# A 16-state scan of which the second direction is taken by channel chunk, three states at a time, with every third scan input made by TensorE

**Profile.** How to read it: one execution, slowest core, us unless ns; L and a number is a source line. 1 busy time by engine, 2 the same in 40 slices (tenths; PEclk the granted TensorE clock), 3 DMA queues, 4 the chain that set the end, 5 groups by cost and what they waited for, 6 DMA issues and landing times. The chain is left out here.

```text
span 358.9 us, 6140 instructions; the slowest of 8 cores (355.8 to 359.1 us)
## 1 busy us (share of the span) xinstructions
PE 299.6 (83%) x2468; PEld 175.8 (49%) x2468; DVE 203.2 (57%) x320; ACT 121.9 (34%) x265; POOL 83.5 (23%) x70
## 2 busy tenths in 40 slices
PE   1799999966987967888789999999999949779983
PEld 1684478633433523444477354554544425646562
DVE  4999966899999999999956212211121111010113
ACT  1111153789998765866204300000100000000013
POOL 1000003025789986666621000000000000000000
PEclk9999999955999999999999999999999978998998
DMA  7999500899999070320209999999999999999970
GB/s 182 331 329 246 117 2 0 271 312 338 348 341 344 22 265 2 131 66 2 66 0 290 338 308 325 343 342 342 347 345 341 339 349 336 322 330 342 341 265 25
DMA packets 12324, 86.89 MB, mean 242 GB/s; under 512 B 1612, under 2 KB 2364, under 8 KB 3912
## 3 DMA queue, kind: packets, MB, share of 16 engines
q1 hardware_dynamic: 12140, 86.39, 73.5%
q10 hardware_dynamic: 156, 0.11, 0.1%
HBM read 86.27 MB, written 0.22 MB: 241 GB/s over the span
## 5 line engine op out<-in xcount | busy, mean ns | idle before, releaser
L946 POOL TENSOR_TENSOR flow<-flow,c_row 128x864 f32<-128x864 f32 x29 | 58.5, 2016 | 27.9 <-DVE flow L1073 26.5
L1073 DVE TENSOR_TENSOR_SCAN flow<-decay,psum 128x864 f32<-128x864 f32 x32 | 62.5, 1953 | 1.1
L647 PE MATMUL psum<-flow,ident 128*128 128x432 f32 x116 | 51.3, 566 | 8.3 <-POOL flow L946 7.9
L1517 ACT ACTIVATE mix_flat<-psum 128x192 f32<-128x192 f32 x16 | 5.3, 331 | 138.2 <-PE psum L1457 138.2
L1561 DVE TENSOR_TENSOR mix_flat<-psum,owner 128x288 f32<-128x288 f32 x16 | 7.3, 457 | 76.1 <-PE psum L1465 76.1
L856 ACT ACTIVATE decay<-first_late,a_neg 128x280 f32<-128x280 f32 x96 | 43.6, 522 | 12.5 <-DVE flow L1073 8.6
L647 PEld LDWEIGHTS psum<-flow,ident 128*128 128x128 f32 x116 | 21.0, 199 | 25.7 <-issue 13.4
L1543 DVE COPY rows<-psum 128x384 f32<-128x384 f32 x16 | 8.9, 558 | 39.7 <-PE psum L1162 36.9
L1162 PE MATMUL psum<-early_slots,xs_flat 128*16 128x384 f32 x252 | 31.4, 488 | 0.0
L1465 PE MATMUL psum<-mix_flat 128*72 128x192 f32 x128 | 24.7, 337 | 7.2 <-ACT mix_flat L1517 7.2
L1457 PE MATMUL psum<-early_slots,rows 128*32 128x192 f32 x504 | 27.4, 343 | 3.8 <-DMA early_slots<-in_experts 3.8
(11 more groups left out here) (227 smaller groups left out, 422.1 us busy)
## 6 DMA issues: line engine op xcount, KB each, us to landing
early_slots<-in_experts SPq DMA_DIRECT2D x42, 1152.0 KB, 29.4
late_slots<-in_experts SPq DMA_DIRECT2D x11, 1152.0 KB, 24.4
middle_slot<-in_experts SPq DMA_DIRECT2D x6, 1152.0 KB, 28.9
early_slots<-in_x_rest SPq DMA_DIRECT2D x3, 1512.0 KB, 18.6
w_slot<-in_experts SPq DMA_DIRECT2D x2, 1152.0 KB, 35.9
late_slots<-in_experts SPq DMA_DIRECT2D x2, 768.0 KB, 36.2
early_slots<-in_x_rest SPq DMA_DIRECT2D x2, 756.0 KB, 18.3
pack<-in_pack SPq DMA_DIRECT2D x1, 1201.5 KB
```

Of the source, the lines that this page charges most:

```text
L647: last = nc.tensor.matmul(bank(mem, Y_BANK[d] + a, HALF), mem.ident, half(flow(u), a), start=n == 0, stop=n == NS - 1, skip_group_check=True)
L946: nc.gpsimd.tensor_tensor(chunks(flow(u)), chunks(flow(u)), mem.c_row[u % C_ROWS].unsqueeze(1).broadcast_to([128, CH, T]), ALU.mult).then_ ...
L1073: nc.vector.tensor_tensor_scan(tile[:, order], mem.decay[u % DECAYS][:, order], in_psum()[:, order], 0.0, ALU.mult, ALU.add).then_inc(scan ...
```

**Timings so far.**

| | busy, us | share of the span |
|---|---|---|
| PE (TensorE) | 299.6 | 83% |
| DVE (VectorE) | 203.2 | 57% |
| ACT (ScalarE) | 121.9 | 34% |
| POOL (GpSimd) | 83.5 | 23% |
| span of the profiled core | 358.9 | time of that execution: 362.12 |

**Reference program.**

```python
def step(hst, inp):
    u_t, dt_t, B_t, C_t = inp
    dA = jnp.exp(dt_t[:, :, None] * A)
    hst = hst * dA + (dt_t * u_t)[:, :, None] * B_t[:, None, :]
    y = jnp.einsum('bdn,bn->bd', hst, C_t)
    return (hst, y)
...
y = jnp.swapaxes(ys, 0, 1) + u * D
y = y * jax.nn.silu(z)
return y @ out_w.T
...
fwd_out = _mamba(h, ...)
bwd_out = _mamba(h[:, ::-1], ...)[:, ::-1]
```

**Modification.** From unit 17 on (before: from unit 29) a unit is one channel chunk with three states, so 15 states make five groups of three units (c = 0, 1, 2). The input of the third unit of each group is a TensorE product instead of a VectorE multiplication: dt*u of the last chunk is transposed once in three blocks of tokens, ScalarE makes diagonal matrices out of the identity and the transposed B values (nine small activations a group), and one product per block and bank gives dt*u times B. The C rows of the second direction's states 1 to 15 are no longer spread by TensorE and copied by ScalarE: C is written to DRAM once and read back with a broadcast, three rows at a time. The B rows are spread for three states at once. The ring of scan outputs has three tiles from unit 20 on (before: from 24). Gate and output order at the end of the mixer, and the size of the early part of an expert load, change too.

```diff
-FIRST_PART = W2_COLS // 2
+FIRST_PART = 3 * T
+BLOCKS = ((0, 96), (96, 224), (224, T))
...
-WHOLE_UNITS = 2 * NS - CH
-ROWS = [*range(27), 29, 27, 30, 28, 31]
-SHORT_RING = 24
+WHOLE_UNITS = NS + 1
+THREES = (2 * NS - WHOLE_UNITS) // CH
+SHORT_RING = 20
 OUTPUT_UNITS = tuple(range(NS + 2, 2 * NS - 2)) + (NS + 4, NS + 7, NS + 10, NS + 12)
-SKIP_UNITS = {8: (0, 0), 10: (0, 1), NS + 4: (1, 0), NS + 6: (1, 1)}
+SKIP_UNITS = {8: ((0, 0),), 10: ((0, 1),), NS: ((1, 0), (1, 1))}
...
+        def states(t):
+            return range(WHOLE_UNITS - NS + CH * t, WHOLE_UNITS - NS + CH * (t + 1))
...
+            return (mem.u[0], mem.c_rows, mem.last_c)[c_place(t)]
+        def c_place(t):
+            return 0 if t == 0 else 2 - t % 2
...
-        def in_psum():
-            return mem.psum[:, IN_BANK * BANK:IN_BANK * BANK + W]
+        def in_psum(u=0):
+            at = B_BANK if u >= WHOLE_UNITS and three(u)[1] == 1 else IN_BANK
+            return mem.psum[:, at * BANK:at * BANK + W]
...
+                def load_c(t):
+                    first = states(t)[0]
+                    src = w["c_kept"][first:first + CH].rearrange("n t -> (n t)").unsqueeze(0).broadcast_to([128, W])
+                    sp.dma_start(c_rows(t), src).then_inc(c_loaded[c_place(t)], 16)
+                sp.wait_ge(lazy_freed, lazy("xd", 1, 0) + 1)
+                sp.dma_start(w["c_kept"], mem.xd[1][NS:BC]).then_inc(c_saved, 16)
+                sp.wait_ge(c_saved, 16)
+                sp.wait_ge(y_added, 11)
+                load_c(0)
                 sp.wait_ge(lazy_made, len(LAZY))
                 for pair in range(EARLY, EARLY + MIDDLE):
                     load_pair(sp, mem, w, pair, loaded)
+                sp.wait_ge(z_made, WHOLE_UNITS)
+                load_c(1)
+                sp.wait_ge(y_added, WHOLE_UNITS + CH - 1)
+                load_c(2)
                 sp.wait_ge(gated, 2)
                 load_w1(sp, mem, w, EARLY + MIDDLE, loaded)
-                sp.wait_ge(y_added, NS + 6)
                 load_w2_part(sp, mem, w, EARLY + MIDDLE, slice(0, FIRST_PART), loaded)
+                for t in range(CH, THREES):
+                    sp.wait_ge(z_made, WHOLE_UNITS + CH * (t - 1))
+                    load_c(t)
                 sp.wait_ge(decayed, UNITS)
+                sp.wait_ge(spread_in_made, THREES)
                 load_w2_part(sp, mem, w, EARLY + MIDDLE, slice(FIRST_PART, W2_COLS), loaded)
...
+                def turn_last_chunk():
+                    pe.wait_ge(lazy_freed, len(LAZY))
+                    for b, (low, high) in enumerate(BLOCKS):
+                        nc.tensor.transpose(turned(b, NS, 128), mem.xd[1][0:NS, low:high], mem.ident[0:NS, 0:NS])
+                    pe.wait_ge(dtu1_ready, 1)
+                    for b, (low, high) in enumerate(BLOCKS):
+                        last = nc.tensor.transpose(turned(b, 128), chunk(mem.dtu[1], CH - 1)[:, low:high], mem.ident)
+                    last.then_inc(turn_made, 1)
+                def spread_rows(t):
+                    if t == 0:
+                        pe.wait_ge(in_made, WHOLE_UNITS)
+                        pe.wait_ge(row_kept, WHOLE_UNITS)
+                    else:
+                        pe.wait_ge(scanned, WHOLE_UNITS + CH * t - 1)
+                    for k, n in enumerate(states(t)):
                         for a in range(2):
                             low, high = max(k * T, a * BANK), min((k + 1) * T, (a + 1) * BANK)
                             if low < high:
-                                last = nc.tensor.matmul(last_rows()[:, low:high], mem.pick[:, col:col + 1].broadcast_to([SPLIT, 128]),
+                                last = nc.tensor.matmul(b_rows()[:, low:high], mem.pick[:, n:n + 1].broadcast_to([SPLIT, 128]),
                                                         mem.split[1][:, low - k * T:high - k * T], start=True, stop=True, skip_group_check=True)
                     last.then_inc(b_made, 1)
+                def spread_in(t):
+                    u = WHOLE_UNITS + CH * t + CH - 1
+                    pe.wait_ge(diag_ready, t + 1)
+                    pe.wait_ge(scanned, u - 1)
+                    into = in_psum(u).rearrange("p (k t) -> p k t", k=CH)
+                    for b, (low, high) in enumerate(BLOCKS):
+                        size = high - low
+                        scales = diag(b).rearrange("p (k t) -> p k t", k=CH)
+                        for ks in ((slice(0, 2), slice(2, 3)) if high + T <= BANK else (slice(0, 1), slice(1, 3))):
+                            last = nc.tensor.matmul(into[:, ks, low:high], mem.dtu_turned[0:size, b * 128:(b + 1) * 128], scales[:, ks],
+                                                    start=True, stop=True, skip_group_check=True)
+                    last.then_inc(spread_in_made, 1)
...
+                    if u >= WHOLE_UNITS and three(u)[1] == 1:
+                        spread_in(three(u)[0])
                     if u == WHOLE_UNITS - 1:
-                        spread_last_b()
+                        spread_rows(0)
+                    if u > WHOLE_UNITS and three(u)[1] == CH - 1 and u < UNITS - 1:
+                        spread_rows(three(u)[0] + 1)
...
+                    if u == NS - 1:
+                        turn_last_chunk()
...
+                def keep_turned():
+                    act.wait_ge(turn_made, 1)
+                    for b, (low, high) in enumerate(BLOCKS):
+                        nc.scalar.activation(mem.b_turned[0:high - low, b * NS:(b + 1) * NS], turned(b, NS, 128), ACT.Copy)
+                        last = nc.scalar.activation(mem.dtu_turned[0:high - low, b * 128:(b + 1) * 128], turned(b, 128), ACT.Copy)
+                    last.then_inc(turn_kept, 1)
+                def make_diag(t, blocks):
+                    if t == 0:
+                        act.wait_ge(turn_kept, 1)
+                        act.wait_ge(turn_made, 2)
+                        act.wait_ge(in_made, WHOLE_UNITS)
+                        act.wait_ge(c_saved, 16)
+                    else:
+                        act.wait_ge(spread_in_made, t)
+                    for b in blocks:
+                        size = BLOCKS[b][1] - BLOCKS[b][0]
+                        for k, n in enumerate(states(t)):
+                            last = nc.scalar.activation(diag(b, k), mem.ident[0:size, 0:size], ACT.Copy,
+                                                        scale=mem.b_turned[0:size, b * NS + n:b * NS + n + 1])
+                    if blocks[-1] == len(BLOCKS) - 1:
+                        last.then_inc(diag_ready, 1)
...
-                    if NS <= u < NS + CH:
-                        skip(1, u - NS)
+                    if u == NS - 1:
+                        for c in range(CH):
+                            skip(1, c)
+                    if u == NS:
+                        keep_turned()
+                    if u == WHOLE_UNITS:
+                        make_diag(0, (0, 1, 2))
+                    if u > WHOLE_UNITS and three(u)[1] == CH - 1 and three(u)[0] + 1 < THREES:
+                        make_diag(three(u)[0] + 1, (0, 1))
+                    if u > WHOLE_UNITS and three(u)[1] == 0:
+                        make_diag(three(u)[0], (2,))
...
-                        pool.wait_ge(row_kept, len(ROWS))
-                        nc.gpsimd.tensor_tensor(flow(u), flow(u), mem.last_c, ALU.mult).then_inc(z_made, 1)
+                        wait_c(pool, three(u)[0])
+                        nc.gpsimd.tensor_tensor(flow(u), flow(u), c_rows(three(u)[0]), ALU.mult).then_inc(z_made, 1)
...
+                def spread_by_pe(u):
+                    return u >= WHOLE_UNITS and three(u)[1] == CH - 1
                 def scan(u):
-                    ve.wait_ge(in_made, u + 1)
+                    if spread_by_pe(u):
+                        ve.wait_ge(spread_in_made, three(u)[0] + 1)
+                    else:
+                        ve.wait_ge(in_made, u + 1 - sum(spread_by_pe(v) for v in range(u)))
...
-                    state_in(u)
-                    if u == UNITS - 1:
-                        gate_chunk(0)
+                    if not spread_by_pe(u):
+                        state_in(u)
                     scan(u)
                     if u in (NS + 2, NS + 3):
                         gate(u - NS - 2)
-                gate_chunk(1)
+                gate_chunk(0)
                 ve.wait_ge(scanned, UNITS)
-                ve.wait_ge(row_kept, len(ROWS))
+                wait_c(ve, THREES - 1)
                 for k in range(1, CH):
                     tile = chunk(flow(UNITS - 1), k)
-                    nc.vector.tensor_tensor(tile, tile, chunk(mem.last_c, k), ALU.mult).then_inc(last_z_made, 1)
+                    nc.vector.tensor_tensor(tile, tile, chunk(c_rows(THREES - 1), k), ALU.mult).then_inc(last_z_made, 1)
+                gate_chunk(1)
                 gate_chunk(2)
```

(84 more changed lines are left out.)

27 lines of the change are left out of this document (10 added, 17 removed).

**After the run.** The kernel needs nearly the same time, 0.41% less.

| | before | after |
|---|---|---|
| time, median of 6 runs each | 362.98 us (362.58 to 363.37) | 361.22 us (361.02 to 362.48) |
| ratio, 95% interval | | 0.9959 (0.9945 to 0.9973) |
| span of the profiled core | 358.9 us | 360.6 us |
| PE busy | 299.6 us | 307.7 us |
| DVE busy | 203.2 us | 198.4 us |

The kernel is 0.41% faster, about 1.5 us by the ratio (1.0 to 2.0 by its interval).

The account below looks back on a forecast made before the run. VectorE was taken to set the mixer's pace, with all behind it starting when it ends. 4.3 us saved, less 0.6 (end), 1.0 (TensorE stalls) and 0.6 (late diagonals), gave 2.1: 362.65 - 2.1 = 360.6 us, range 358.2 to 363.0.

Parts of the forecast that it names:

- VectorE's multiplications set the pace: In the mixer, VectorE's 32 units of one multiplication (1.06 us) and one scan (1.95 us) set the pace, almost without idle time.
- Four of five multiplications count, 4.3 us: Of five multiplications taken off VectorE (5.3 us), the last unit's is not on the path; four count, 4.3 us.
- 0.6 us lost at the end: Mixer's end: first chunk's gate follows the last scan, two output products waiting for it stand ahead of add 30; 0.6 us.
- Stalls of TensorE in the middle three groups, 1.0 us: TensorE, 8.6 us busy a group against VectorE's 8.1, just about keeps up; stalls of 0.2 to 0.4 us each, 1.0 in all.
- ScalarE's diagonals late around unit 21, 0.6 us: Around unit 21, where ScalarE also changes tables for the gate, its diagonals may come late: 0.6 us.
- The loads of C are covered: The loads of C lie where the DMA engines are nearly idle and should be covered; no loss counted.
- What the mixer gains reaches the end: All behind the mixer, expert stream included, starts when it ends, so its gain or loss should reach the end one for one.
- The sum: Whole kernel: 4.3 - 0.6 - 1.0 - 0.6 = 2.1 us gained, from 362.65 to 360.6 us.

**Why the prediction was right, and where its sizes were off.**

Forecast were 360.6 us (358.2 to 363.0), a gain of 2.1 us; measured 361.22 us, 0.41% less than before. The main cause of the measured outcome: VectorE sets the pace of the mixer, and four of its multiplications left the path. That was worth 4.4 us in a run in which all but 0.35 us of its waits had been taken away (the last group made as before, the gate's Silu later, the output products between the adds left out). In the changed kernel the engines that took over the work were late and gave back 2.1 us of it, and the end of the mixer grew by 0.7 us. What is left, 1.6 us, is what the mixer became shorter by (1.58 us), and the kernel gained about as much, 1.5 us (1.0 to 2.0). Below, a unit is one scan with its input, counted from 0 to 31; from unit 17 on three units make a group.

- **VectorE's multiplications set the pace.** Right, and shown both ways. With the inputs made by VectorE again and the grouping and the C rows from DRAM kept, the stretch from the first multiplication of the second direction to scan 30, the last but one, took 45.0 us as before the change. With TensorE making them, and the three delays named above taken away, it took 40.64 us.
- **Four of five multiplications count, 4.3 us.** Right, and a little low. With the fifth undone, and the order of the gates with it, the time to scan 30 was the same 42.7 us and the end 0.70 us shorter. The four are worth 45.01 - 40.64 = 4.37 us even with a wait of 0.35 us still in it. Two scans without a gap take 3.80 us, some 0.14 us less than two apart, which the sum had not.
- **0.6 us lost at the end.** Right in size: 10.80 us from scan 30 to the first layer statistics instead of 10.09. It was put down to the gate behind the last scan and to the output products that wait for it, and the trace agrees: the first gate followed the last scan without a wait for TensorE. One thing was missed: the fifth input product stands ahead of the add of unit 29, which began 1.68 us after scan 30 did and not 1.01. That add ended before the last scan did and held nothing here. Had only the gate been put ahead of that scan, it would have held the gate by an estimated 0.4 us (the add ended 3.40 us after scan 30 began; with both undone the gate started at 2.96).
- **Stalls of TensorE in the middle three groups, 1.0 us.** Right in kind, a little short. TensorE was busy 25.4 of 26 us from 146 to 172 us, and VectorE waited 0.38, 0.47 and 0.39 us for the B rows at the start of the last three groups, 1.24 us. With the 16 output products between the adds left out, all three waits were gone. In program order the spread of a group's B rows (0.54 us) stood behind an add and an output product and had only the last scan of the group before, 1.95 us, to be done in.
- **ScalarE's diagonals late around unit 21, 0.6 us.** Right in mechanism, but put at half its size: the waits for inputs were 0.78 us at unit 25 and 0.34 us at unit 19, 1.12 us in all. With the gate's Silu and its two table loads (0.93 + 1.28 + 1.28 us) nine units later the 0.78 us were gone on seven cores and the stretch took 42.0 us. The wait at unit 19 was not forecast. There the trace has TensorE wait 0.99 us for the first nine diagonals, which come after six copies of the transposed values; no run moved them, so this cause is read from the trace only.
- **The loads of C are covered.** Right: each group's 432 KB landed in 4.5 to 7.1 us, and no wait of VectorE or GpSimd in the mixer names them.
- **What the mixer gains reaches the end.** Right, within 0.4 us, by the mean span of the eight cores: it fell by 4.2 us where the mixer became 4.3 us shorter (all three delays taken away) and rose by 3.0 us where the mixer became 2.8 us longer (all inputs by VectorE). The time, that of the slowest core, follows it less closely: with the Silu late and without the output products the mixer took 52.8 us on nearly all cores, and the kernels gained 3.8 and 1.9 us.
- **The sum.** 4.37 + 0.35 = 4.7 us without any wait, less 2.36 us of waits gives 2.3 us, as measured (45.01 - 42.72 = 2.29); less 0.71 us at the end 1.58 us. The forecast of 2.1 us was 0.5 us too high: the waits were put at 1.6 us and were 2.4, the end at 0.6 and was 0.7, and part of that was made up by luck, since the multiplications were put at 4.3 us and were worth 4.7.
- **Gains don't add where one engine waits for two others.** Leaving TensorE's 16 output products out removed 1.24 us of waits and gave 0.74 us: the wait for ScalarE's diagonal, 0.78 us, became 1.16 us.

**What to carry to other kernels.**

Work moved off the engine that sets the pace pays what the receiving engine can deliver in time, in its own program order: list, for each moved item, when its input is ready, what stands ahead of it in that engine's order, and when the pacing engine wants it. The last item of a loop is a case of its own; here the fifth product saved nothing, since the path at the end ran over GpSimd and the adds, and together with the gate order that came with it, it cost 0.7 us. A table load on the engine that newly feeds the path belongs where that engine has nothing due: moved there, it gave back 0.75 us. The same may hold for a one-time copy, which was not tried.

**What the runs showed of the hardware.**

**The granted clock of TensorE fell on some cores and not on others that did the same.** With the inputs back on VectorE, TensorE was busy 7.4 to 7.8 of 10 us from 150 to 170 us (8.3 to 8.4 before the change, 9.5 to 10.0 after) and then waited 2.7 us for a gate: on four cores the clock fell to 0.50 to 0.73 in a stretch of 4 us, and the same twelve matmuls took 3.09 us instead of 1.63 on one of them; on four others it stayed at 1.00. Behind the mixer, too, the profiled execution of the changed kernel differs from the one of before. Two stretches on its slowest core (busy us and count of PE, PEld, DVE, ACT, POOL; then granted clock, DMA share, GB/s):

```profile
184.00:194.00 10.00, 9.04 (x79) 7.54 (x79) 6.98 (x26) 4.93 (x12) 1.73 (x8) 1.00 0.78 228
194.00:204.00 10.00, 9.51 (x59) 4.32 (x63) 2.19 (x8) 2.98 (x7) 0.82 (x1) 0.66 0.78 246
```

Before, the clock of this stretch was 1.00 on the slowest core, and the first-layer expert products from the early slots took 31.4 us on all eight; after, they took 32.6 to 33.7 us on four. In the profiles of the five experiments one to four cores took 32.1 to 33.1 us. It may be part of why that execution was the slowest of its six: from the first layer statistics to the end its cores took 173.1 to 177.4 us, before 171.8 to 175.1. Over all timed executions the mean granted clock is no lower with the change (0.963) than in the two series of the kernel before (0.960 and 0.962). Whether the shorter mixer brings the drop about or chance does stays open.

**VectorE and GpSimd got in each other's way once.** At the end of the changed mixer, VectorE's two C products of 288 columns (both operands in SBUF) ran while GpSimd did the third, and took 1.42 us; where GpSimd's came at another time they took 0.82 us:

```profile
176.36 0.80 POOL L1100 TENSOR_TENSOR flow<-flow 128x288 f32<-128x288 f32 x1
176.42 1.42 DVE L1231 TENSOR_TENSOR flow<-flow 128x288 f32<-128x288 f32 x2
```

GpSimd's item kept its 0.80 us (0.79 before), so VectorE alone paid, 0.6 us. The run with all inputs on VectorE had the same overlap and 1.28 or 1.29 us; the one with the last group as before had none, and 0.82 us. It lay in a wait and cost no time. The Trainium skill ("SBUF — State Buffer", section "Who interferes with whom") has it that only the port pair that the two engines share causes contention, and that it's an exclusive lock. By that rule VectorE would start when GpSimd ends, at 177.16, and end 0.82 us later, at 177.98; the trace has 177.84, so it agrees within 0.14 us.
